# Expert products from three fp32r parts, with twelve row buffers and an uneven split of the pairs over two rounds

**Profile.** One profiled execution on the slowest core, in us unless ns is written; L12 is line 12 of the kernel. 1 busy time (PEld: TensorE's weight loads), 2 busy tenths in 40 slices (PEclk: granted clock), 3 DMA queues, 4 the chain that ended last, 5 costly groups with the idle time before them and its releaser, 6 DMA issues.

```text
span 777.9 us, 16465 instructions
## 1 busy us (share of the span) xinstructions
PE 706.9 (91%) x5389; PEld 601.3 (77%) x5389; DVE 515.4 (66%) x1214; ACT 416.3 (54%) x962; POOL 409.4 (53%) x445
## 2 busy tenths in 40 slices
PE   5889898968999998999899899998998897999995
PEld 3566665657997998798787677887785675999994
DVE  5788868699549756986499642453799241656665
ACT  4678758648569547972045445442254445444431
POOL 3004777577788779500267777100277766244432
PEclk9999999989999999999789999999699999999998
DMA  9512654302322270000255666300078865799997
GB/s 288 203 41 76 185 170 143 109 15 102 106 76 76 87 221 8 2 2 3 64 155 172 191 205 208 97 0 0 22 229 251 275 204 170 240 293 288 318 307 222
DMA packets 96894, 113.24 MB, mean 146 GB/s; under 512 B 8908, under 2 KB 87352, under 8 KB 96568
## 3 DMA queue, kind: packets, MB, share of 16 engines
q1 hardware_dynamic: 83000, 74.43, 33.0%
q0 software_dynamic: 13824, 37.91, 13.4%
HBM read 59.71 MB, written 52.59 MB: 144 GB/s over the span
## 4 chain that ended last, share of the span: by engine, by line
PE 68%; DVE 11%; DMA 5%; ACT 4%; issue 4%; POOL 3%; SPq 3%; DVEq 0%; ACTq 0%; POOLq 0%
PE pYb L1758 11%; PE qb L1580 7%; PE bank L1691 5%; PE bank L1683 4%; PE pU L1818 3%; PE pP L1809 3%; PE pYb L1746 3%; PE bank L1678 3%; PE bank L1729 3%; PE pP L1783 2%; DVE Vr L1370 2%; POOL ys L868 2%; PE bank L1701 2%; PE tx L1571 2%; PE pPT L1849 2%
## 5 line engine op out<-in xcount | busy, mean ns | idle before, releaser
L868 POOL DMA_INDIRECT ys<-xs x144 | 150.5, 1045 | 80.9 <-ACT xs L916 48.6
L1758 PE MATMUL pYb<-we_sb,xsT 128*128 x576 | 147.6, 398 | 5.7 <-issue 3.6
L727 POOL DMA_INDIRECT rows<-ring,place x128 | 126.6, 989 | 43.7 <-issue 42.4
L1758 PEld LDWEIGHTS pYb<-we_sb,xsT 128*128 128x128 f32 x576 | 103.1, 195 | 31.8 <-issue 20.5
L916 ACT ACTIVATE xs<-pYb,xs 128x256 f32<-128x256 f32 x144 | 60.5, 471 | 87.2 <-PE pYb L1758 87.2
L1580 PE MATMUL qb<-wq,qx 128*128 128x392 f32 x256 | 91.3, 506 | 5.9 <-DVE qkv L1168 5.8
L1370 DVE SCALAR_TENSOR_TENSOR Vr<-bank,twoI 128x512 f16<-128x512 f32 x123 | 74.7, 679 | 12.3 <-PE bank L1678 12.3
L1580 PEld LDWEIGHTS qb<-wq,qx 128*128 128x128 f32 x256 | 48.0, 195 | 40.2 <-issue 9.0
L916 ACT ACTIVATE xsT<-pYb 128x512 f32<-128x512 f32 x72 | 43.0, 598 | 62.1 <-PE pYb L1746 62.0
L897 POOL TENSOR_TENSOR xin<-xin,yin 128x1024 f32<-128x1024 f32 x16 | 38.5, 2404 | 63.2 <-DMA xin<-in_x 57.9
L916 ACT ACTIVATE Xr<-bank 128x512 f16<-128x512 f32 x100 | 56.8, 611 | 13.8 <-PE bank L1691 11.4
(11 more groups left out here) (242 smaller groups left out, 1598.6 us busy)
## 6 DMA issues: line engine op xcount, KB each, us to landing
xs<-rows SPq DMA_DIRECT2D x144, 129.0 KB, 3.0
yin<-ys SPq DMA_DIRECT2D x32, 512.0 KB, 5.8
ring<-in_x SPq DMA_DIRECT2D x16, 512.0 KB, 8.7
xin<-in_x SPq DMA_DIRECT2D x16, 512.0 KB, 6.5
out<-obuf SPq DMA_DIRECT2D x16, 512.0 KB, 3.6
v_dram<-qkv SPq DMA_DIRECT2D x16, 256.0 KB
GR<-v_dram SPq DMA_DIRECT2D x16, 256.0 KB
ys<-xs POOLq DMA_INDIRECT x144, 3.3
```

Source lines behind the costliest of these rows:

```text
L727: gp.indirect_dma_start(rows[r], bass.IndirectOffsetOnAxis(ap=place[:, q, r, t:t + 1], axis=0), ring[q % 3][:, t, columns(r)], None).then_ ...
L868: gp.indirect_dma_start(ys[r], bass.IndirectOffsetOnAxis(ap=xs[slot][:, t, id_of(r)].bitcast(I32), axis=0), xs[slot][:, t, x_of(r)], None) ...
L1758: ins = mm(pYs[n % 2][:, t], xsT[n % 2][:, t, c], we_sb[:, c, bass.ds(at, D)], start=(c == 0), stop=(c == DC - 1))
```

**Timings so far.**

| measure | value |
|---|---|
| time, median of 3 (lowest, highest) | 779.95 us (777.84, 780.94) |
| the profiled execution's own time, and its span | 779.68 us, 777.9 us |
| busy share of the span: TensorE, its weight loads, VectorE, ScalarE, GpSimd | 91%, 77%, 66%, 54%, 53% |
| first round: first transposes of rows, first panel product | 386.15 us, 484.65 us |
| first elimination on VectorE: blocks copied, factors done | 385.41 us, 442.5 us |
| second round: first transposes of rows, last gate scaling on ScalarE done | 551.24 us, 652.8 us |
| GpSimd's indirect transfers to HBM (144) | 150.5 us, 1045 ns each |
| expert products on TensorE (576 entries, two to a product) | 147.6 us, 398 ns each |
| DMA share in 600 to 620 us, in 680 to 740 us | 0.89, 0.92 to 1.00 |

**Reference program.**

```python
gate = softmax(x @ Wg + bg)                      # (4, 2048, 8)
topk_vals, topk_idx = top_k(gate, 2)
gate_sparse = ...                                # the two gates, divided by their sum
y = einsum('bsi,eoi->bseo', x, We) + be          # We is (8, 256, 256)
out = einsum('bseo,bse->bso', y, gate_sparse)
```

```python
Au = A @ u;  denom = 1 + u @ Au
A = A - outer(Au, Au) / denom
M = M + outer(v, (k @ q) * Au / denom);  o = M @ q
```

**Patch.** Each expert product, rows times weights, becomes the sum of three fp32r products: high rows with high weights, high rows with low weights, low rows with high weights. ScalarE rounds the weights to their high part in eight pieces towards the end of the second stage, and GpSimd subtracts to get the low part. For the rows ScalarE's copy out of PSUM now rounds to the high part, and VectorE makes the low part by a subtraction of 128x512 per pair; these subtractions stand between the operations of the elimination, in proportion to the time that it has taken, except for the round's last ones. Row buffers go from eight to twelve, the transposes run two pairs ahead instead of one, the first round takes 40 pairs and the second 32. The transposes of the factors move to the last three pairs of a round. The splits of the gates and output weights on VectorE move behind the updates, and the clearing of LT moves from GpSimd to VectorE.

```diff
@@ -114,11 +114,15 @@
     ROW = D + 2
-    SLOTS = 8
+    SLOTS = 12
+    MAIN_SLOTS = 8
+    FIRST_PAIRS = 40
+    AHEAD = 2
+    WE_PIECES = 8
     BIG = 8388608.0
     Y_PARTS = ((0, 10), (10, 21), (21, 32))
-    Y_AFTER = 23
-    V_AFTER = SLOTS + 2
+    LATE_PAIRS = 3
+    V_AFTER = SLOTS
@@ -202,6 +206,9 @@
+    WHOLE_DONE = max(i for i, (s, n, step, it) in enumerate(turns) if n == HALVES and step == "T" and it >= low_of(s, n))
+    assert WHOLE_DONE + WE_PIECES < len(turns)
@@ -288,10 +295,20 @@
             sb = sb_in(sm)
-            we_sb = sb("we_sb", [P, DC, E * D])
-            ring2 = sb("ring2", [P, QT_TILES, D + 4])
+            with ExitStack() as sw:
+                we_sb = sb_in(sw)("we_sb", [P, DC, E * D])
+            we_lo = sb("we_lo", [P, DC, E * D], F32R)
+            with ExitStack() as sw:
+                ring2 = sb_in(sw)("ring2", [P, QT_TILES, D + 4])
+            we_hi = sb("we_hi", [P, DC, E * D], F32R)
+            RD = sb("RD", [P, BLK])
+            sb("pad2", [P, BLK])
+            found = sb("found", [P, 2 * RANKS])
+            table = sb("table", [P, 2 * RANKS], I32)
+            with ExitStack() as sw:
+                xs = [sb_in(sw)(f"xs{i}", [P, 2, ROW]) for i in range(MAIN_SLOTS, SLOTS)]
             chosen = sb("chosen", [P, RANKS, NP, E], BF16)
@@ -308,9 +325,6 @@
             skip = sb("skip", [P, RANKS, E])
-            found = sb("found", [P, 2 * RANKS])
-            table = sb("table", [P, 2 * RANKS], I32)
@@ -397,14 +411,15 @@
                 work = sb("work", [P, BLK, BLK])
-                prod = sb("prod", [P, BLK, BLK])
-                below = sb("below", [P, BLK, BLK])
-                RD = sb("RD", [P, BLK])
+                prod = sb("prod", [P, BLK - 1, BLK])
+                below = sb("below", [P, BLK, BLK], BF16)
                 YTs = sb("YTs", [P, NP, BLK])
                 YT = [sb(f"YT{i}", [P, B, P]) for i in range(2)]
-                LT = [sb(f"LT{i}", [P, B, P]) for i in range(2)]
-                xs = [sb(f"xs{i}", [P, 2, ROW]) for i in range(SLOTS)]
-                xsT = [sb(f"xsT{i}", [P, 2, DC, P]) for i in range(2)]
+                with ExitStack() as sx:
+                    LT = [sb_in(sx)(f"LT{i}", [P, B, P]) for i in range(2)]
+                xs_hi = [sb(f"xs_hi{i}", [P, 2, DC, P], F32R) for i in range(AHEAD + 1)]
+                xs_lo = [sb(f"xs_lo{i}", [P, 2, DC, P], F32R) for i in range(AHEAD + 1)]
+                xs = [sb(f"xs{i}", [P, 2, ROW]) for i in range(MAIN_SLOTS)] + xs
             with ExitStack() as s3:
@@ -416,6 +431,7 @@
                 pYa = ps_in(s3c)("pYa", [P, BLK // 2, P])
+                pXs.append(pYa[:, 12:16, :].rearrange("p (t c) m -> p t c m", c=DC))
...
@@ -574,6 +593,16 @@
+        def pairs_of(j):
+            return range(FIRST_PAIRS) if j == 0 else range(FIRST_PAIRS, RANKS * PAIRS)
+        def uses(s):
+            return len(range(s, RANKS * PAIRS, SLOTS))
+        def we_piece(i):
+            per = DC * E * D // WE_PIECES
+            return i * per // (E * D), slice(i * per % (E * D), i * per % (E * D) + per)
@@ -628,7 +657,7 @@
                     sp.dma_start(xs[slot][:, t], rows[r][bass.ds(at, P), :]).then_inc(xs_loaded[slot], 16)
-                k = n - PAIRS - V_AFTER
+                k = n - FIRST_PAIRS - V_AFTER
                 if k == 0:
@@ -647,11 +676,11 @@
+            sp.wait_ge(y_full, len(Y_PARTS) * NJ)
             for k in range(2):
                 load_x_again(k, k)
             for s in range(SLOTS):
-                sp.wait_ge(ys_sent[s], RANKS * PAIRS // SLOTS * 32)
-            sp.wait_ge(y_full, len(Y_PARTS) * NJ)
+                sp.wait_ge(ys_sent[s], uses(s) * 32)
             load_ys(0, 0)
@@ -837,6 +866,12 @@
+            for i in range(WE_PIECES):
+                pool.wait_ge(we_high, i + 1)
+                c, cols = we_piece(i)
+                gp.tensor_tensor(we_lo[:, c, cols], we_sb[:, c, cols], we_hi[:, c, cols].bitcast(F32), ALU.subtract)\
+                    .then_inc(we_split, 1)
@@ -874,9 +909,7 @@
                     gp.tensor_copy(YT[par][:], ident[:].unsqueeze(1).broadcast_to([P, B, P])).then_inc(yt_blank, 1)
-                    if j == 0:
-                        gp.memset(LT[par][:], 0.0).then_inc(lt_blank, 1)
-                for n in range(j * PAIRS, (j + 1) * PAIRS):
+                for n in pairs_of(j):
                     send_back(n)
@@ -1023,13 +1056,19 @@
                     second_weight(NQR - 1)
+                if 0 <= i - WHOLE_DONE < WE_PIECES:
+                    if i == WHOLE_DONE:
+                        act.wait_ge(we_loaded, 16)
+                        act.wait_ge(product, i + 1)
+                    c, cols = we_piece(i - WHOLE_DONE)
+                    copy(we_hi[:, c, cols], we_sb[:, c, cols]).then_inc(we_high, 1)
             def keep_xs(n):
                 act.wait_ge(xsT_full, n + 1)
-                if n >= 2:
-                    act.wait_ge(ys_full, n - 1)
-                copy(xsT[n % 2][:], pXs[n % 2]).then_inc(xsT_kept, 1)
+                if n > AHEAD:
+                    act.wait_ge(ys_full, n - AHEAD)
+                copy(xs_hi[n % (AHEAD + 1)][:], pXs[n % (AHEAD + 1)]).then_inc(xs_high, 1)
@@ -1038,10 +1077,12 @@
             for j in range(NJ):
-                keep_xs(j * PAIRS)
-                for n in range(j * PAIRS, (j + 1) * PAIRS):
-                    if n + 1 < (j + 1) * PAIRS:
-                        keep_xs(n + 1)
+                pairs = pairs_of(j)
+                for n in pairs[0:AHEAD]:
+                    keep_xs(n)
+                for n in pairs:
+                    if n + AHEAD in pairs:
+                        keep_xs(n + AHEAD)
                     weigh(n)
@@ -1427,6 +1468,15 @@
+            def low_xs(n):
+                i = n % (AHEAD + 1)
+                dve.wait_ge(xs_high, n + 1)
+                split_low(xs_lo[i][:], pXs[i], xs_hi[i][:]).then_inc(xsT_kept, 1)
+            def chain_time(r):
+                return (r + 4) / sum(2 * (q + 4) for q in range(1, BLK))
@@ -1435,9 +1485,11 @@
+                pairs = pairs_of(j)
+                early = len(pairs) - 1 - LATE_PAIRS
+                split, spent = 0, 0.0
@@ -1447,15 +1499,27 @@
                                             work[:, c + 1:BLK, c:c + 1].broadcast_to([P, r, BLK]), ALU.mult))
+                    spent += chain_time(r)
+                    while split < min(early, int(early * spent)):
+                        low_xs(pairs[split])
+                        split += 1
                     st.wait()
                     st.done(v.scalar_tensor_tensor(work[:, c + 1:BLK], prod[:, 0:r], RD[:, c:c + 1],
                                                    work[:, c + 1:BLK], ALU.mult, ALU.subtract, reverse1=True))
+                    spent += chain_time(r)
+                    while split < min(early, int(early * spent)):
+                        low_xs(pairs[split])
+                        split += 1
                     st.wait()
+                for n in pairs[split:early]:
+                    low_xs(n)
                 st.done(v.tensor_tensor(work[:], work[:], below[:], ALU.mult))
                 st.wait()
                 v.memset(work[:].rearrange("p a b -> p (a b)")[:, 0:BLK * BLK:BLK + 1], 1.0)\
                     .then_inc(blocks_factored, 1)
+                for n in pairs[early:early + AHEAD]:
+                    low_xs(n)
                 for part, (c0, c1) in enumerate(Y_PARTS):
@@ -1465,6 +1529,9 @@
                     ins.then_inc(y_kept, 1)
+                    if part == 0:
+                        for n in pairs[early + AHEAD:]:
+                            low_xs(n)
                 dve.wait_ge(y_kept, len(Y_PARTS) * (j + 1))
@@ -1473,8 +1540,9 @@
                 if j == 0:
-                    split_gates()
-                    split_out_weights()
+                    dve.wait_ge(ys_full, FIRST_PAIRS)
+                    for par in range(2):
+                        v.memset(LT[par][:], 0.0).then_inc(lt_blank, 1)
                     dve.wait_ge(lt_blank, 2)
@@ -1500,6 +1568,8 @@
                     update(K - 1)
+                    split_gates()
+                    split_out_weights()
@@ -1738,12 +1808,12 @@
                 pe.wait_ge(xs_loaded[slot], 32 * (n // SLOTS + 1))
-                if n >= 2:
-                    pe.wait_ge(xsT_kept, n - 1)
+                if n > AHEAD:
+                    pe.wait_ge(xsT_kept, n - AHEAD)
                 at = x_of(r).start
                 for t in range(2):
                     for c in range(DC):
-                        ins = tr(pXs[n % 2][:, t, c], xs[slot][:, t, at + c * P:at + (c + 1) * P], ident[:])
+                        ins = tr(pXs[n % (AHEAD + 1)][:, t, c], xs[slot][:, t, at + c * P:at + (c + 1) * P], ident[:])
                 ins.then_inc(xsT_full, 1)
@@ -1755,8 +1825,10 @@
                     for c in range(DC):
-                        ins = mm(pYs[n % 2][:, t], xsT[n % 2][:, t, c], we_sb[:, c, bass.ds(at, D)],
```

(24 more changed lines are left out.)

**After the run.** The edit cost 0.92% of the run time.

The changed kernel takes 786.98 us (median of 8 runs, 783.59 to 791.02), the kernel before 780.12 us beside it. The ratio is 1.0092, with a 95% interval of 1.0063 to 1.0121: slower by about 7 us, where 15 us less had been forecast.

A forecast was written before the change was run, and what follows sets the result against it. The prediction took VectorE's elimination and GpSimd's sends to bound the expert rounds. Savings of some 4 us in the first and 14 us in the second were summed as about 16 us, giving 765 us, between 756 and 775.

The forecast's parts named there:

- The new twelve: Expert rounds, TensorE: a pair's twelve fp32r products take about 1.4 us, with 0.45 us of transposes about 1.85 instead of 2.17.
- VectorE and GpSimd set the end: Expert rounds: VectorE's elimination, grown from 57 to about 82 and 77 us, and GpSimd's 2.54 us a pair bound them.
- 386 + 82 + 12 = 480 us: First round: start, VectorE's elimination and the late factors' transposes add to 480 us, some 4 us earlier, with four more pairs.
- 638 us for the second: Second round: about 551 + 77 + 10 = 638 instead of 652 us, 14 us less.
- the 64 sends of the second round: Second round, GpSimd: its 64 sends take 81 us and end near the round's forecast end of 638 us.
- Twelve buffers let TensorE run that much further ahead: Expert rounds: buffers reload only after GpSimd's 2.54 us send of a pair; twelve extend TensorE's lead; no separate gain given.
- The rival that was named: Both rounds: subtractions wait for late row loads, stall elimination and PSUM buffers, some 5 us each, to 790 us; slower: 0.07.
- Sum: about 16 us: Whole kernel: total forecast saving of about 16 us, with weights' split and gate splits off the path, output stage unchanged.
- The two parts, 4 and 14 us: Forecast savings of the two expert rounds: some 4 us in the first, 14 us in the second.

**Why the prediction was wrong.**

The main cause: in the changed kernel TensorE is held by its own instruction stream and not by its products. For each tile of 128 rows the sequencer, which feeds TensorE its instructions, reads the expert's column offset from a table (0.30 us), works on it (0.17 us), makes addresses from it and issues the products; for the two tiles of a pair that comes to 2.5 us. With fp32 products a dense pair, one that nothing outside TensorE delays, took 2.17 us, with the reads and without them. With fp32r the products and transposes of a pair need 1.84 us, and the stream does not fit under them: a pair takes 2.56 us. With the reads and the register addresses taken out of the changed kernel it took 773.8 us instead of 787.0. The Trainium skill (Advanced Engine Details and Errata, section Sequencer Loop) says that a control instruction starts executing in the sequencer's microcode, while an engine instruction is pushed into a queue. The trace agrees in that the reads and register operations stand on the sequencer's own track, and the first product of a tile starts 0.73 us after its read.

What the slow pair costs is TensorE's lead over GpSimd. GpSimd sends a pair back to HBM in 2.54 us at best, in both kernels, and a buffer is loaded again only after its send. A TensorE that is faster than this runs ahead until the buffers are used up, and can start the panel products while sends are still left. These are the first round's last sends in the kernel before, in the changed kernel, and in the changed kernel without reads and register addresses (timelines of GpSimd):

```profile
489.93 0.96 POOL L868 DMA_INDIRECT ys<-xs  x1 [0.30 <-issue]
...
501.61 0.96 POOL L903 DMA_INDIRECT ys<-xs  x1 [0.30 <-issue]
...
501.17 0.96 POOL L903 DMA_INDIRECT ys<-xs  x1 [0.30 <-issue]
```

The first panel product started at 484.65, 501.38 and 491.36 us: 5.3 us, 0.2 us and 9.8 us ahead of them. At 2.56 us a pair the lead is gone.

- "The new twelve should cost about 1.4 us, and with transposes a pair takes about 1.85 instead of 2.17 us on TensorE." This is the step that failed. As time of the products it was right: 1.84 us once reads and addresses were gone. As time of a pair it left out what the sequencer does between the tiles. The spacing of 0.12 us came from a stage in which products follow each other without a gap. The pair is 0.71 us longer than forecast, and 0.39 us longer than a dense pair before. This is not lost on every pair: in the kernel before, too, 14 of the 34 distances from pair to pair in the first round were above 2.5 us.
- "VectorE and GpSimd set the end." VectorE did not. Its elimination grew as foreseen in kind, and ended at 481 us in the first round, not 468, because it was fed at the pairs' pace (it waited 17.0 us for ScalarE's copies of the rows); but with all its subtractions left out the time stayed at 786.8 us. GpSimd came near: 66 of 78 sends of the first round up to 500 us followed the one before them with no wait but their own issue. But its 2.54 us are not what made a pair 2.56: without reads and register addresses, and with the same sends, dense pairs went down to 1.84 us.
- "386 + 82 + 12 = 480 us" for the first round, and 638 us for the second. Even without reads and register addresses it was 491.4 and 644.5 us. There the sends do hold the rows back (20 us of waits for rows), the first round's last rows are in at 476 us, and the factors' transposes come behind them from 478 us: three parts of 1.1 to 1.4 us, each followed by VectorE's copies of 2.4 to 2.8 us, up to the first panel product at 491.4 us. The prediction counted the 64 sends of the second round, but not the 80 of the first, 102 us by its own price of 1.27, and added the 12 us to VectorE's end at 468 (471 in that run) and not to the last rows. So with a stream that fits, the changed kernel came to 6 us below the kernel before and not 15; and since the kernel before gains 6.7 us when its own reads and addresses are taken out (773.2 us), the change as such was worth nothing there.
- "Twelve buffers let TensorE run that much further ahead." In the changed kernel they could not act: the waits for rows disappeared because TensorE had become as slow as the sends. With one fp32 product in place of the three parts, and everything else of the change kept, they did: a dense pair took 2.17 us and waits for rows fell from 6.7 to 1.3 us. But the time was 778.7 us, a ratio of 0.9991 to the kernel before (0.9966 to 1.0016): no gain that can be told from zero.
- The rival that was named, subtractions that stall the elimination, to 790 us, came near the measured time by the wrong mechanism: TensorE waited 1.3 us in all for a low part of the rows.
- "Sum: about 16 us." The two parts, 4 and 14 us, make 18; no term is given for the difference, and it is small beside the miss.

That the weights' rounding and the moved gate splits stay off the path was not tested by itself, and no run contradicts it: in five variants with the same rounding the first transposes of rows started at 385.9 to 387.8 us, against 386.15 before. It is also open what the address arithmetic costs without the reads: with the columns fixed and the reads kept a dense pair took 1.86 us, but with one read a round the arithmetic went as well, and a pair took 1.85 us.

**What to carry to other kernels.**

The spacing of products in one stage is a price for another only if the instructions between them are the same: count reads into registers, address arithmetic and the issue itself per tile, and compare their sum with the time that the products on the array need. Shorter products pay only until the stream that feeds them, or the next engine down the line (here GpSimd's sends), becomes the longer one. A wait named "issue" that comes back tile after tile (69 times here, 15 before) is a sign to look at the sequencer's own lines.

**What the runs showed of the hardware.**

The sequencer's reads and address arithmetic were hidden in a dense pair as long as their sum stayed under the time of the products. A read every tile, with products at fixed columns, left a pair at 1.86 us; products with an address that lay ready in a register, and no read, at 1.85 us; neither, at 1.84 us; a read and new addresses in every tile, at 2.56 us.

GpSimd's indirect transfers of 128 rows took 0.96 us each and followed each other at 1.27 us at best, in the kernel before and in the changed one.

The granted clock fell after the late transposes of the factors. In the two stretches up to 500 us TensorE was busy for 3.69 and 3.86 us of 5, while it waited for VectorE's copies; then the clock was 0.67 for 5 us, and the first panel product took 3.09 us in place of the 1.53 us of the kernel before (stretches of the changed kernel: us, busy time of TensorE, weight loads, VectorE, ScalarE and GpSimd, granted clock, DMA share, GB/s):

```profile
490.00:495.00 5.00, 3.69 (x29) 2.91 (x27) 4.80 (x6) 1.32 (x3) 3.71 (x4) 1.00 0.76 216
495.00:500.00 5.00, 3.86 (x29) 3.19 (x29) 3.50 (x4) 1.24 (x4) 1.92 (x2) 1.00 0.62 160
500.00:505.00 5.00, 3.07 (x8) 2.25 (x8) 2.71 (x7) 0.83 (x3) 1.92 (x2) 0.67 0.60 175
505.00:510.00 5.00, 4.33 (x23) 4.34 (x24) 1.98 (x5) 2.55 (x6) 0.00 (x0) 0.99 0.19 58
```

Between the two levels, 1.2 and 2.4 GHz, 0.67 means that about two thirds of these 5 us ran at the lower one. What brought it about is not shown: without reads and register addresses TensorE was busy for less still, 2.78 us of the last 5 before the panel products, and the clock stayed at 1.00 in the 5 us that followed.
